# The output projection of an attention kernel as three products of high and low parts

### Which function is being tuned?

```python
x = hidden_states
xn = layernorm(x)
x = x + attention(xn) + experts(xn)

# the end of attention(): 16 heads of 16 features
memory_output = exp_prob * out_fine + (1.0 - exp_prob) * out_coarse
output = gate * memory_output + (1.0 - gate) * local_output   # local: causal linear attention
output = output.transpose(0, 2, 1, 3).reshape(B, S, H)
return output @ w_o.T
```

### What was edited?

The transposed output and the weight are each split in a high part (rounded to fp32r) and a low part (what is left), and the projection adds high x high, high x low and low x high, in fp32r. The weight's parts are made once, by ScalarE and VectorE. For the output, ScalarE's eviction of the transposes' bank rounds to the high part; a product of the negative identity with the high part then accumulates onto the same bank (`outLow`), and ScalarE evicts what is left as the low part. `outLow` stands where `oproj` stood, and `oproj` moves behind `hidden` and `fold`.

```diff
         order += [("coarseT", b, t, 0), ("keys", b, t, 0)]
         if i > 1:
+            order.append(("outLow", *tiles[i - 2], 0))
+        order += [("state", b, t, 0), ("hidden", b, t, 0), ("fold", b, t, 0)]
+        if i > 1:
             order.append(("oproj", *tiles[i - 2], 0))
-        order += [("state", b, t, 0), ("hidden", b, t, 0), ("fold", b, t, 0)]
...
-    order += [("rows", last, NT - 1, 0), ("outT", last, NT - 2, 0), ("rest", last, NT - 1, 0),
-              ("oproj", last, NT - 2, 0), ("outT", last, NT - 1, 0), ("oproj", last, NT - 1, 0)]
+    order += [("rows", last, NT - 1, 0), ("outT", last, NT - 2, 0), ("outLow", last, NT - 2, 0),
+              ("rest", last, NT - 1, 0), ("oproj", last, NT - 2, 0), ("outT", last, NT - 1, 0),
+              ("outLow", last, NT - 1, 0), ("oproj", last, NT - 1, 0)]
...
-        attT = [sb(f"attT{q}", [P, KC, P]) for q in range(2)]
+        attT = [[sb(f"attT{q}{i}", [P, KC, P], F32R) for i in range(2)] for q in range(2)]
+        wo = [sb(f"wo{i}", [P, KC, H], F32R) for i in range(2)]
+        minus = sb("minus", [P, P], F32R)
...
-            "keys": s_ktok, "scores": s_probs, "outT": s_attT, "coarseT": s_coarseT, "hidden": s_hid,
+            "keys": s_ktok, "scores": s_probs, "outT": s_attL, "coarseT": s_coarseT, "hidden": s_hid,
...
# TensorE
-                            mm = pe.transpose(ps[:, m * P:(m + 1) * P], att[:, m * P:(m + 1) * P], c["ident"][:, :])
+                            mm = pe.matmul(ps[:, m * P:(m + 1) * P], att[:, m * P:(m + 1) * P], c["ident"][:, :],
+                                           start=(m == 0), stop=True, is_transpose=True, skip_group_check=(m > 0))
+                    elif what == "outLow":
+                        if (b, t) == (0, 0):
+                            pe.wait_ge(s_minus, 1)
+                        since(pe, s_attT, b * NT + t + 1)
+                        mm = pe.matmul(ps[:, 0:H], minus[:, :], attT[t % 2][0][:, :, :].rearrange("p k n -> p (k n)"),
+                                       start=False, stop=True, skip_group_check=True)
                     elif what == "oproj":
-                        since(pe, s_attT, b * NT + t + 1)
+                        if (b, t) == (0, 0):
+                            pe.wait_ge(s_wol, 1)
+                        since(pe, s_attL, b * NT + t + 1)
                         for m in range(KC):
-                            mm = pe.matmul(ps[:, 0:H], attT[t % 2][:, m, :], c["wo"][:, m, :],
-                                           start=(m == 0), stop=(m == KC - 1))
+                            mm = three(pe, ps[:, 0:H], [attT[t % 2][i][:, m, :] for i in range(2)],
+                                       [wo[i][:, m, :] for i in range(2)], m == 0, m == KC - 1)
...
# ScalarE
+            act.activation(wo[0][:, :, :], c["wo"][:, :, :], ACT.Copy).then_inc(s_wo, 1)
+            act.activation(minus[:, :], c["ident"][:, :], ACT.Copy, scale=-1.0).then_inc(s_minus, 1)
...
-                        act.activation(attT[t % 2][:, :, :], ps[:, 0:H].rearrange("p (k n) -> p k n", k=KC),
+                        act.activation(attT[t % 2][0][:, :, :], ps[:, 0:H].rearrange("p (k n) -> p k n", k=KC),
                                        ACT.Copy).then_inc(s_attT, 1)
+                    elif what == "outLow":
+                        act.activation(attT[t % 2][1][:, :, :], ps[:, 0:H].rearrange("p (k n) -> p k n", k=KC),
+                                       ACT.Copy).then_inc(s_attL, 1)
...
# VectorE, ahead of the tiles
+            dve.wait_ge(s_wo, 1)
+            dve.tensor_tensor(wo[1][:, :, :], c["wo"][:, :, :], wo[0][:, :, :].bitcast(F32),
+                              ALU.subtract).then_inc(s_wol, 1)
```

More of the change, by code:

```diff
@@ L1152 @@
 GATHERS = 3
-NO_BANK = ("weights", "qmean", "mexp", "mask", "fine", "rest", "rows", "fold", "state", "coef")
+NO_BANK = ("weights", "outLow", "qmean", "mexp", "mask", "fine", "rest", "rows", "fold", "state", "coef")
 RING = [x for x in ATT_ORDER if x[0] not in NO_BANK]
@@ L1232, in attention_phase @@
                  ("mean", "norms", "keys", "scores", "outT", "coarseT",
-                  "hidden", "values", "local", "gate", "state", "oproj")}
+                  "hidden", "values", "local", "gate", "state", "oproj", "outLow")}
         s_valT = sem("a_valT")
@@ L1242, in attention_phase @@
             sem("a_coarse"), sem("a_coarseT"), sem("a_hid"), sem("a_e"), sem("a_prod"))
-        s_rest, s_att, s_attT = sem("a_rest"), sem("a_att"), sem("a_attT")
+        s_rest, s_att, s_attT, s_attL = sem("a_rest"), sem("a_att"), sem("a_attT"), sem("a_attL")
+        s_wo, s_minus, s_wol = sem("a_wo"), sem("a_minus"), sem("a_wol")
         stage_times = {
             "mean": 1, "norms": NB3 * NT, "keys": NT, "scores": 4 * NT, "outT": NT, "coarseT": NT, "hidden": NT,
-            "values": 2 * NT, "local": NT, "gate": NT, "state": STATES, "oproj": NT}
+            "values": 2 * NT, "local": NT, "gate": NT, "state": STATES, "oproj": NT, "outLow": NT}
         last_reader = {
             "mean": s_mean, "norms": s_with,
-            "keys": s_ktok, "scores": s_probs, "outT": s_attT, "coarseT": s_coarseT, "hidden": s_hid,
+            "keys": s_ktok, "scores": s_probs, "outT": s_attL, "coarseT": s_coarseT, "hidden": s_hid,
             "values": s_valT, "local": s_local, "gate": s_e, "oproj": s_sum}
@@ L1337, in walk @@
                     what, b, n, j = item
-                    if what in NO_BANK and what != "state":
+                    if what in NO_BANK and what not in ("state", "outLow"):
                         continue
@@ L1343, in walk @@
                         continue
-                    ps = use_bank(pe, item) if what != "state" else sums
+                    if what == "state":
+                        ps = sums
+                    elif what == "outLow":
+                        ps = bank(("outT", b, n, 0))
+                    else:
+                        ps = use_bank(pe, item)
                     if what == "mean":
@@ L1482, in walk @@
                         continue
-                    if what not in ("keys", "outT", "coarseT", "hidden", "values", "gate",
+                    if what not in ("outLow", "keys", "outT", "coarseT", "hidden", "values", "gate",
                                     "mexp", "norms", "rows"):
@@ L1498, in walk @@
                         continue
-                    ps = bank((what, b, n, j))
+                    ps = bank(("outT" if what == "outLow" else what, b, n, j))
                     since(act, ready[what], b * stage_times[what] + nth(what, n, j))
@@ L1554, in walk @@
                     t = n
-                    if what in ("mexp", "coarseT", "keys", "hidden", "outT", "values", "gate", "mask", "rows"):
+                    if what in ("outLow", "mexp", "coarseT", "keys", "hidden", "outT", "values", "gate", "mask", "rows"):
                         continue
```

### What does the profiler show before the change?

How to read it: one execution, slowest core, us unless ns; L and a number is a source line. 1 busy time by engine, 2 the same in 40 slices (tenths; PEclk the granted TensorE clock), 3 DMA queues, 4 the chain that set the end, 5 groups by cost and what they waited for, 6 DMA issues and landing times. The chain is left out here.

```text
span 691.9 us, 23781 instructions
## 1 busy us (share of the span) xinstructions
PE 606.5 (88%) x8674; PEld 507.9 (73%) x8674; DVE 497.3 (72%) x1317; ACT 353.4 (51%) x870; POOL 317.8 (46%) x419
## 2 busy tenths in 40 slices
PE   1989989989992999999999789888898889988895
PEld 0778878878882899999999667666676666666663
DVE  3475475655754566666666667999989988789986
ACT  4548558557461444444444335564656455546552
POOL 1057065164260830000000034777777787667775
PEclk9999999999996899999999957999999999799996
DMA  8025637347155334544443360232623262323120
GB/s 302 33 69 225 199 106 250 139 145 254 60 195 202 113 114 148 153 145 146 154 139 124 100 235 17 65 94 65 219 64 94 65 219 64 95 64 94 34 64 31
DMA packets 60622, 88.20 MB, mean 127 GB/s; under 512 B 8364, under 2 KB 46476, under 8 KB 60524
## 3 DMA queue, kind: packets, MB, share of 16 engines
q1 hardware_dynamic: 50732, 66.22, 28.7%
q0 software_dynamic: 7520, 20.07, 8.8%
q10 hardware_dynamic: 2272, 0.53, 0.4%
HBM read 46.54 MB, written 40.24 MB: 125 GB/s over the span
## 5 line engine op out<-in xcount | busy, mean ns | idle before, releaser
L1674 POOL DMA_INDIRECT yg<-d_grouped_y,from_row x64 | 63.3, 989 | 15.8 <-issue 11.9
L1503 ACT ACTIVATE with_mem<-a_ring 128x340 f32<-128x340 f32 x128 | 47.7, 459 | 14.6 <-PE a_ring L1361 14.6
L87 PE MATMUL e_up<-wb,xb 128*128 x144 | 53.0, 368 | 1.4 <-DVE xb L995 1.4
L977 ACT ACTIVATE hb<-e_h 88x256 fp32r<-88x256 f32 x72 | 27.5, 381 | 52.2 <-PE e_h L952 52.2
L1009 DVE TENSOR_TENSOR h_sb<-e_up,silu 128x176 f32<-128x176 f32 x72 | 24.6, 342 | 36.0 <-ACT silu L972 36.0
L87 PE MATMUL e_y<-wd,hb 88*128 x146 | 48.8, 334 | 1.0 <-DVE hb L1016 1.0
L1611 DVE TENSOR_TENSOR probs<-a_ring,causal_s 128x256 f32<-128x256 f32 x128 | 45.1, 414 | 3.6 <-PE a_ring L1380 3.5
L88 PE MATMUL e_up<-wb,xb 128*128 x144 | 47.0, 326 | 0.0
L89 PE MATMUL e_up<-wb,xb 128*128 x144 | 47.0, 326 | 0.0
L972 ACT ACTIVATE silu<-e_up 128x176 f32<-128x176 f32 x72 | 22.9, 318 | 41.8 <-PE e_up L89 41.8
L1597 DVE TENSOR_SCALAR rn<-with_mem 128x80 f32<-128x80 f32 x32 | 30.0, 939 | 17.2 <-ACT with_mem L1503 17.2
(11 more groups left out here) (281 smaller groups left out, 2043.3 us busy)
## 6 DMA issues: line engine op xcount, KB each, us to landing
v<-d_rows SPq DMA_DIRECT2D x77, 128.0 KB, 2.0
d_grouped_y<-y_sb SPq DMA_DIRECT2D x73, 128.0 KB, 1.9
d_v<-v_half SPq DMA_DIRECT2D x8, 544.0 KB, 4.3
d_q<-halves SPq DMA_DIRECT2D x8, 512.0 KB, 3.0
d_k<-halves SPq DMA_DIRECT2D x8, 512.0 KB, 3.1
total<-d_base SPq DMA_DIRECT2D x8, 512.0 KB, 3.8
out<-total SPq DMA_DIRECT2D x7, 512.0 KB, 3.5
v<-d_v SPq DMA_DIRECT2D x6, 544.0 KB, 9.6
```

Of the source, the lines that this page charges most:

```text
L87: pe.matmul(out, a[0], b[0], start=start, stop=False)
L977: act.activation(hb[o][0][:, :, :], ps_h[o][0:FC, 0:2 * P].rearrange("p (k n) -> p k n", k=2), ACT.Copy).then_inc(s_hh, 1)
L1503: act.activation(with_mem[(b * NT + t) % 3][:, j:NP:PP, :], ps[:, 0:KC * WN].rearrange("p (m w) -> p m w", m=KC), ACT.Copy).then_inc(s_wit ...
L1674: pool.indirect_dma_start(yg[tile % GATHERS][:, k, :], None, d["grouped_y"], bass.IndirectOffsetOnAxis(ap=c["from"][:, k, tile:tile + 1], ...
```

### How fast was the old version?

| What | Value |
|---|---|
| Time, median of 3 runs | 688.42 us (687.51 to 692.06) |
| The profiled execution: time, span | 693.79 us, 691.9 us |
| Mean granted TensorE clock | 0.938 of full speed |
| Busy: TensorE, VectorE, ScalarE, GpSimd | 606.5, 497.3, 353.4, 317.8 us |
| Share of the span: TensorE, VectorE, ScalarE, GpSimd | 88%, 72%, 51%, 46% |

### What was expected?

It took VectorE, busy nearly all of each tile and waiting only for TensorE's norms, as the bound. Tiles add 3 us, head 0.5, end 0.5, and the clock gives back some 2: forecast 690.5 us, 685 to 695.

### Faster or slower?

The edit cost 1.3% of the run time.

| | Before | After |
|---|---|---|
| Time, median of 10 runs each | 689.69 us (686.24 to 692.06) | 697.98 us (694.12 to 704.47) |
| Ratio, 95% interval | | 1.0131 (1.0095 to 1.0166): slower by 1.3%; the medians lie 8.3 us apart |
| Span of the profiled execution, granted clock | 691.9 us, 0.938 | 692.9 us, 0.953 |
| Mean span of 25 executions before and 12 after, mean granted clock | 688.0 us, 0.9514 | 695.9 us, 0.9486 |
| Of it at the low one of the two clock levels, 2 x (1 - clock) x span | 66.9 us | 71.6 us |

The two profiled executions lie only 1.0 us apart in span, since the one of before was a slow one of its kernel and the one of after a quick one; durations of single instructions can be read from them, the difference of the totals cannot.

A forecast was written before the change was run, and what follows sets the result against it.

The forecast's parts named there:

- The norms start 0.2 us later.: Attention stage, TensorE: state waits for the key eviction, and the norms start near 634.2 us instead of 634.00, 0.2 us later.
- the six products alone: Projection on TensorE: six reduced-precision products of 256 columns, 0.12 us apart, the first 0.22 us, about 0.8 us together.
- Half of that shows in each of 32 tiles, 3 us.: Attention tiles: the VectorE, GpSimd and TensorE loop spans two tiles, so half of 0.2 us shows: 32 x 0.1 = 3 us.
- What counts is when the norms start.: Attention stage: VectorE's only long wait, 12.5 us over 29 tiles at the clamp, goes back to TensorE's norms product.
- The second eviction is hidden, and the last tile's costs 0.5 us.: ScalarE, attention tiles: the second eviction, about 0.38 us, falls under state and hidden; the last tile's adds about 0.5 us.
- The addition to the total only changes places.: VectorE, attention tiles: the addition to the total only changes places with the fold.
- The head, 0.5 us.: Start of the kernel: the split of the weight adds about 0.5 us.
- The low clock gives 2 us back.: TensorE where its clock is low: the projection shrinks by more, giving back some 2 us.
- The strongest way to the other side, 683 us by a higher clock or an earlier key eviction.: Attention stage: clock stays up or key eviction is waited for less, norms 0.25 us earlier, about 683 us; over 1% faster 0.14.

### Why was the prediction wrong?

The change costs 1.3% (689.69 to 697.98 us, ratio 1.0131 with an interval of 1.0095 to 1.0166); the forecast was 690.5 us, 685 to 695, a change within 1%. The loss has two parts that were each measured. **The larger one is the output's low part**, the product with the negative identity and the second eviction: without those two the changed kernel takes 1.0041 of the time before, so they are worth about 0.9%, some 6 us (the two intervals leave 0.4 to 1.4%). **The smaller is the move** of the projection behind `state` and `hidden`: made alone in the old kernel, with the old fp32 products, it costs 0.46% (1.0013 to 1.0079), some 3 us. Together that is the 1.3% that was measured.

**The step that failed** is the price of the low part. The prediction held the second eviction hidden in every tile and gave the low part 0.5 us, at the end of the kernel alone; taking the low part out gave back about 6 us. The 3 us that the prediction charged to the tiles come near to what the move costs, but by luck: they stood for a late start of the norms in each of 32 tiles, and a regular tile lost nothing. And the clock, put at 2 us of gain, was a loss.

In the prediction's own terms, a change of +2 us was 3 for the tiles, 0.5 at the head, 0.5 at the end and 2 given back by the clock, on a time before of 688.4 us, the median of three runs. Measured were +8.3, on 689.7 us, the median of ten: 0.7 at the head, 0.6 at the end (from VectorE's last `rest` addition on, 7.86 us before and 8.46 after), 1.4 in one tile of each later batch, and about 1.7 that go with the clock, an estimate. The other 4 us have no place in the traces yet.

Point by point:

- *The norms start 0.2 us later.* Right in kind, 0.34 us measured (2.85 to 3.19 us after the output's first transpose). The state does wait for the key eviction, as was said, and `state` and `hidden` take the 0.84 us that were expected. Short were the six products alone (0.91 us to the norms, estimated 0.8).
- *Half of that shows in each of 32 tiles, 3 us.* The mechanism fails for a regular tile: it takes 8.38 us in both traces. VectorE's clamp, which waits for the norms, runs beside an addition on GpSimd (1.27 us) and ends 0.06 us after it, however late it starts: its wait grew by 3.4 us in sum, and its own time fell by 3.8. Its mean went from 1001 to 870 ns, and twice in the old kernel, started 0.19 us before GpSimd was through, it took 0.25 us. In a regular tile the clamp starts 0.07 us after GpSimd's addition in the old kernel, 0.41 us after it in the changed one and 0.57 with the move alone, and the tile takes 8.38 us in all three: half a microsecond of lateness is free there. Earliness is not. In nine tiles of the kernel with two products in place of six the clamp started up to 0.14 us ahead of the addition, took 0.20 us, and the tile lasted about 7.7 us. So for a regular tile what the prediction took for a slope is a step, and the old kernel stood about 0.1 us behind it. That all tiles could be kept ahead of it is not shown: behind each of those nine but the last, the next tile took 8.38 us or more. The Trainium skill, "SBUF — State Buffer", section "Who interferes with whom", has the rule that VectorE and GpSimd share one pair of ports as an exclusive lock, that a tensor_scalar can be one of the forms that need it, and that the later of the two blocks until the other is done; the trace agrees with it (the clamp ends 0.06 to 0.07 us after GpSimd's addition).
- *"What counts is when the norms start."* It does not set the regular tile, as shown above, and the times do not follow it. With the norms put off by 0.22 us in the old kernel, by doing one product of `hidden` twice, it lost 0.71% at an unchanged clock (66.3 against 66.9 us at the low level); that product is also work for TensorE. With the norms 0.55 us earlier than in the old kernel, because the projection stood behind them, the changed kernel was still 0.57% slower than the old; there TensorE had no slack left (0.1 us of waiting for the merged output in 29 tiles). With the norms late but the low part gone, the loss was 0.41%. And the move alone put the norms off by 0.49 us and cost 0.46%, of which about 1.9 us stand in three tiles where VectorE waits for the projection. How much of the rest is the late start was not separated.
- *The second eviction is hidden, and the last tile's costs 0.5 us.* This is the step that failed by most. In a regular tile the eviction is hidden as was said: it ends at 633.14 us, and the products that read it start at 633.73, behind `hidden`. Still the low part costs about 0.9%. Of these 6 us, 1.05 are seen at the end of the kernel (from VectorE's last `rest` addition to the end 8.46 us, and 7.41 without the low part), where the transposes, eviction, subtraction, second eviction and six products of the last tiles stand one behind the other:

The chain of waits at the end, after (start, us, what):

```profile
686.29 0.68 PE a_ring L1400 x2
...
686.99 0.39 ACT attT L1535
...
687.43 0.60 PE a_ring L1406
...
688.05 0.39 ACT attT L1538
...
688.58 0.55 PE a_ring L87
...
690.23 0.42 DVE total L1688
```

and before:

```profile
685.88 0.68 PE a_ring L1389 x2
...
686.58 0.39 ACT attT L1512
...
687.11 2.06 PE a_ring L1393 x4
...
689.19 0.42 DVE total L1659
```

From the transposes to the addition 3.31 us became 3.94. The six products save 0.43 us there (1.65 us to the addition, 2.08 before), but between the first eviction's end and the first product 0.14 us became 1.20, the time of the subtraction and the second eviction. Some 1.4 us more, an estimate, go with the clock: 71.6 us at the low level against 67.6 without the low part, at 0.35 us for each, about the slope that the executions of one kernel show among themselves (0.26 to 0.46 in the kernels with ten executions or more). What makes the rest, some 3.5 us of the 6, was not isolated, and the intervals allow it to be much smaller.

- *The addition to the total only changes places.* Not in one tile of each of the three later batches. There VectorE waits for the projection's last product:

After, 618 to 637 us:

```profile
617.86 0.28 PE L89 MATMUL a_ring<-wo,attT 128*128 128x256 f32 x1
...
618.17 0.42 DVE L1688 TENSOR_TENSOR total<-a_ring,total 128x256 f32<-128x256 f32 x1 [0.40 <-PE a_ring L89]
```

In the old kernel the same addition started with no wait (617.52 us), and with the move alone it waited too:

```profile
617.52 0.42 DVE L1659 TENSOR_TENSOR total<-a_ring,total 128x256 f32<-128x256 f32 x1
```

```profile
620.83 0.42 DVE L1659 TENSOR_TENSOR total<-a_ring,total 128x256 f32<-128x256 f32 x1 [0.56 <-PE a_ring L1393]
```

That tile takes 8.87 us, 8.38 to 8.48 before, and 9.03 with the move alone: 1.4 us in three batches by the change, 1.9 by the move alone. Without the low part it takes 8.86 to 8.88 as well, so this wait belongs to the move.

- *The head, 0.5 us.* From the first attention product to the first scores 2.64 us became 3.36: 0.7 us, as expected in kind.
- *The low clock gives 2 us back.* The sign was wrong. The changed kernel had 4.7 us more at the low level (71.6 against 66.9), at 0.35 us each about 1.7 us lost, an estimate. Less work on TensorE makes it no better: with two products in place of six the mean clock was 0.917, 116 us were at the low level, and the time was 1.0147 of before.
- *The strongest way to the other side, 683 us by a higher clock or an earlier key eviction.* Not seen. With the key transposes put first in the changed kernel the norms started earlier than in it (2.97 us against 3.19), but not earlier than before the change (2.85), the clock fell to 0.938, and the time was 1.0149 of before.

A rival that the runs do not bear out: TensorE's long stalls (1.5 to 2 us near 500 us) fall at other places of the tile in the changed kernel. Shifted by 48 instructions to such a place, the old kernel kept its time (1.0012, 0.9982 to 1.0043).

Still open: how the low part costs more than the end and the clock account for, and how much of the clock's part is itself a consequence of the lost slack. TensorE's waiting for the merged output, its slack, was 15.5 us before, 12.9 after and 13.2 without the low part, so slack alone does not tell these apart.

### What carries over to other kernels?

Price a split into high and low parts by its serial chain (round, subtract, evict again), not by the time of its products, and measure it with the low part left out: here six short products in place of two fp32 ones saved nothing, and the low part cost 0.9%, though its eviction was hidden in a regular tile. A product that is moved has been filling a wait; look for the wait that it leaves open (0.49 us for the key eviction here) and for who now waits for it (0.56 us of VectorE) before calling the move free. Whether a later or earlier start is worth anything is read from what the instruction runs beside: half a microsecond later cost a regular tile nothing, because the clamp gave back in duration what it lost in waiting, while a clamp that got ahead of GpSimd's addition shortened its tile by 0.65.

### What did the runs show of the hardware?

- VectorE's clamp of 128x80 takes 0.20 us at best, also when it starts up to 0.17 us ahead of GpSimd's addition of 128x512. Started 0.02 to 1.1 us after it, it takes 1.31 down to 0.23 us and ends about 0.06 us after the addition. A wait of 1.17 us ahead of it left 0.25 us of duration.
- TensorE has gaps of 0.5 to 3 us with no wait behind them, multiples of 256 of its instructions apart in the traces, long ones while the next batch is being loaded near 500 us (1.54 us before, 1.95 after, 2.75 us with 48 more instructions ahead). The Trainium skill, "Runtime: NRT & Kernel Launch", section "Instruction fetch mechanics", says that code is refilled in blocks of 256 instructions and that the cost of crossing one is "mostly hidden". The spacing in the traces agrees; the cost was not hidden in these places, though moving it did not change the time.
- Less work on TensorE came with a lower clock: with four products fewer in each tile than in the changed kernel the granted clock was 0.78 from 620 to 680 us, where the changed kernel had 1.00, and the time was 1.5% above the kernel before.
- Met waits are not free at the start of a program: 175 more instructions of this kind delayed TensorE's first product by 10.6 us (11.94 to 22.53).
